# A cross-attention and routed-expert kernel: TensorE's batch loop as straight code, and the gate's sigmoid as a tanh

### Which function is being tuned?

```python
def feature_map(x): return jnp.where(x > 0, x + 1.0, jnp.exp(x))
n = layernorm(x)
q = n @ Wq.T;  gate = sigmoid(n @ Wg.T + bg)
k, v = split(ctx @ Wkv.T);  q, k = feature_map(q), feature_map(k)
kv_summary = einsum('bhsd,bhse->bhde', k, v);  k_sum = k.sum(axis=-2)
z = 1 / (einsum('bhld,bhd->bhl', q, k_sum) + 1e-6)
attn = einsum('bhld,bhde->bhle', q, kv_summary) * z
x = x + (attn * gate) @ Wo.T
n = layernorm(x)
w, sel = top_k(n @ Wr, 2);  w = softmax(w)
out = x + sum over the two experts e of  w_e * (n @ We[e] + be[e])
```

### What was edited?

PE's loop over the middle batches is a Python loop: its three passes stand one behind the other, with constants in place of registers. The other engines keep their loops. For the gate, sigmoid(x) = (1 + tanh(x/2)) / 2: ACT takes Tanh with a scale of 0.5, DVE multiplies (gate + 1) by the numerator, and the factor of 1/2 goes into the part of the mask that multiplies the numerator's summary (the columns for the sums of k keep 1.0).

```diff
-            link(nc.gpsimd.memset(mask[:, :], 1.0))
+            link(nc.gpsimd.memset(mask[:, 0:P], 0.5))
+            link(nc.gpsimd.memset(mask[:, P:CW], 1.0))
...
                         act.wait_ge(SEMS["biased"], nth("biased", b, i))
-                        nc.scalar.activation(gate[:, i, :], gate[:, i, :], ACT.Sigmoid).then_inc(SEMS["gate"], 1)
+                        nc.scalar.activation(gate[:, i, :], gate[:, i, :], ACT.Tanh, scale=0.5).then_inc(SEMS["gate"], 1)
...
                 dve.wait_ge(SEMS["gate"], nth("gate", b, t))
-                nc.vector.tensor_tensor(num[:, t % 2, :], num[:, t % 2, :], gate[:, t, :], ALU.mult).then_inc(SEMS["ag"], 1)
+                nc.vector.scalar_tensor_tensor(num[:, t % 2, :], gate[:, t, :], 1.0, num[:, t % 2, :], ALU.add, ALU.mult).then_inc(SEMS["ag"], 1)
...
             pe.wait_ge(w_low, 5 * KT)
-            with pe.Fori(0, B - 1) as b:
+            for b in range(B - 1):
                 queries(b)
                 keys(b + 1, b)
             queries(B - 1)
```

### What did one profiled run look like?

The page is one execution under the profiler, slowest core; times in us unless marked ns, Lnnn a source line. Parts: engine busy times, 40 slices in busy tenths (PEclk is TensorE's granted clock), DMA queues, the critical chain, the costliest instruction groups (busy, mean ns, idle before and its releaser), DMA issues.

```text
span 616.9 us, 12946 instructions
## 1 busy us (share of the span) xinstructions
PE 548.1 (89%) x4192; PEld 445.0 (72%) x4193; DVE 325.0 (53%) x857; ACT 197.6 (32%) x348; POOL 165.0 (27%) x193
## 2 busy tenths in 40 slices
PE   6999997999969999978999999994989999998850
PEld 4778786778758878867887887883767788786640
DVE  4453385366416736532663753773456644457653
ACT  5555322434514253442334444432211111111100
POOL 3014644303550131455022151001022000046413
PEclk9999998999979999997999999998899999999985
DMA  8813345612633062264105126859957568769956
GB/s 260 303 36 113 127 146 196 239 37 104 209 135 103 0 239 70 103 207 146 61 36 204 69 104 233 305 177 415 386 175 239 154 185 270 257 221 361 396 197 188
DMA packets 44451, 114.25 MB, mean 185 GB/s; under 512 B 4977, under 2 KB 4977, under 8 KB 43505
## 3 DMA queue, kind: packets, MB, share of 16 engines
q1 hardware_dynamic: 24240, 57.43, 27.8%
q0 software_dynamic: 11232, 39.85, 18.1%
q10 hardware_dynamic: 8928, 16.26, 6.9%
HBM read 66.86 MB, written 46.66 MB: 184 GB/s over the span
## 4 chain that ended last, share of the span: by engine, by line
PE 58%; DMA 11%; issue 7%; DVE 3%; SPq 3%; POOL 3%; ACT 2%; POOLq 0%; DVEq 0%; ACTq 0%
PE pj L1097 17%; PE pj L1099 16%; PE pj L1098 16%; DMA khat<-xs 5%; PE tp L1089 4%; PE tp L1164 3%; DMA out_dram<-wraw 1%; POOL aux L532 1%; PE kvb L1156 1%; PE pj L1184 1%; DMA wraw<-in_L_ffn_We_dram 1%; DMA we_halves<-aux 1%; SPq L365 1%; PE pj L1106 1%; DVE R L805 1%
## 5 line engine op out<-in xcount | busy, mean ns | idle before, releaser
L1097 PE MATMUL pj<-R 128*128 128x512 f32 x448 | 186.9, 417 | 24.6 <-issue 12.2
L1099 PE MATMUL pj<-R 128*128 128x512 f32 x448 | 178.3, 398 | 0.0
L1098 PE MATMUL pj<-R 128*128 128x512 f32 x448 | 177.7, 397 | 0.0
L1097 PEld LDWEIGHTS pj<-R 128*128 128x128 f32 x448 | 86.2, 192 | 43.0 <-issue 14.0
L1099 PEld LDWEIGHTS pj<-R 128*128 128x128 f32 x448 | 85.8, 191 | 19.5
L1098 PEld LDWEIGHTS pj<-R 128*128 128x128 f32 x448 | 86.6, 193 | 15.7
L1097 PE MATMUL pj<-R,aux 128*128 x184 | 77.2, 420 | 5.3 <-issue 4.1
L1099 PE MATMUL pj<-R,aux 128*128 x184 | 72.8, 395 | 0.0
L1098 PE MATMUL pj<-R,aux 128*128 x184 | 72.5, 394 | 0.0
L715 ACT CAST aux<-tp 128x512 fp32r<-128x512 f32 x46 | 26.9, 585 | 122.2 <-PE tp L1164 122.2
L870 DVE SCALAR_TENSOR_TENSOR khat<-buf,khat 128x512 f32<-128x512 f32 x32 | 28.4, 888 | 55.4 <-ACT buf L674 55.3
(11 more groups left out here) (160 smaller groups left out, 685.1 us busy)
## 6 DMA issues: line engine op xcount, KB each, us to landing
we_halves<-aux POOLq DMA_DIRECT2D x14, 1024.0 KB, 5.1
R<-we_halves SPq DMA_DIRECT2D x7, 2048.0 KB, 12.0
khat<-xs SPq DMA_DIRECT2D x46, 256.0 KB
wraw<-in_L_ffn_We_dram POOLq DMA_DIRECT2D x16, 512.0 KB, 6.4
buf<-in_ctx_dram SPq DMA_DIRECT2D x15, 512.0 KB, 3.6
y<-kvbd ACTq DMA_DIRECT2D x23, 256.0 KB
y<-zeros ACTq DMA_DIRECT2D x23, 256.0 KB
wraw<-in_x_dram SPq DMA_DIRECT2D x4, 1024.0 KB, 7.7
```

The source lines that it names most:

```text
L1097: nc.tensor.matmul(bank[:, :], s_hi(k), m_hi(k), start=(k == 0), stop=False)
L1098: nc.tensor.matmul(bank[:, :], s_hi(k), m_lo(k), start=False, stop=False)
L1099: last = nc.tensor.matmul(bank[:, :], s_lo(k), m_hi(k), start=False, stop=(k == KT - 1))
```

### How fast was the old version?

| | |
|---|---|
| time, median of 3 runs | 619.13 us (616.55 to 619.39) |
| the profiled execution's own time | 618.45 us |
| its span, first to last instruction | 616.9 us |
| busy: PE, DVE, ACT, POOL | 548.1, 325.0, 197.6, 165.0 us |
| mean granted clock of TensorE | 0.96 of full |
| data moved | 114.25 MB |

### What was expected?

TensorE was busy 548.1 of 616.9 us, so only its idle or slow-clock time could be won. 14.32 + 5.04 - 1.6 = 17.8 us gained; against the median of 619.13 that gave 601.4 us, range 597.5 to 607.

### Faster or slower?

The edit saved 2.9% of the run time.

The kernel after the change takes **600.19 us** (median of 8 runs, 597.61 to 602.03) against 617.66 us before (8 runs, 616.55 to 619.39): 0.971 of it, interval 0.969 to 0.973. Forecast were 601.4 us, from 597.5 to 607. Two more executions are on record, the profiled one and one of 603.86 us; with both the median is the same. In what follows one execution, 610.22 us of the kernel with straight code alone, ran in a slower state and is left out. The profiled execution took 599.6 us, with a span of 598.1 (before 616.9) and a mean granted clock of 0.973 (before 0.960).

What follows compares the result with a forecast made beforehand.

Steps and rivals of the forecast that it cites:

- Straight code, 14.32 us: PE's two loop back edges, KV to A: without the jumps they become like the exit, 2 x 7.16 us gained.
- the meeting: DVE's fourth L926, before A, slides into POOL's second pair (L530, L532): 1.6 us lost once, bounds none and twice.
- Loops left on ACT and DVE: Their back edges stay, covered by PE's four Q steps: nothing counted, at most some 2 us an edge.
- Tanh, 5.04 us: Start of each batch's keys: no table load, DVE's L870 goes before POOL's L532; 1.68 us gained, three times.
- The gate's product: DVE's L904 becomes (gate + 1) x num in one instruction: no cost, bounds 0.1 us either way.
- The memset: The mask's memset in two pieces on POOL at the start, one more short instruction: costs nothing.
- the back edges of ACT and DVE: Rival: ACT's or DVE's own back edge becomes the bound, up to 2 us an edge, 605.4 us; chance 0.10.
- the keys' gain: Rival: L870 comes 0.15 to 0.3 us too late for the gap ahead of L532, 606.4 us; chance 0.13.
- the "issue" gap: Rival: PE's gap at the edges is not the jump and stays; only the keys' 5.0 us won, 614; chance 0.04.
- Straight code came nowhere too late: Rival: written-out code stalls PE at 48 short-instruction places (KV, logit, prefix); 630 us at 0.6 us each; chance 0.03.

Runs made afterwards that it cites:

- straight code alone: The kernel before with PE's passes written out, the gate still a Sigmoid with its table loads; 605.52 us, 0.977 of the kernel before.
- Tanh alone: The changed kernel with PE's loop put back, keeping Tanh and the half in the mask; 613.5 us, 0.992 of the kernel before.
- the quiet queue: The changed kernel with PE's loop put back, POOL's loads of expert weights waiting until the first Q step is done; 606.35 us, 0.984 of the kernel before.
- the Q step: The changed kernel with PE looping again, its jump back between a batch's first and second Q step; 606.28 us, 0.983 of the kernel before.

### Why was the prediction right, and where it wasn't?

1. **Straight code, 14.32 us.** 7.15 at the first edge, and at the second the same but for the meeting: without it the second edge, too, takes 15.25 us from KV to A. The size was right; the step's words, that "the jump back costs 7.16 us", were not. It costs that at this place: 5.2 to 5.7 us more from KV to Q, which hang on the short KV steps ahead of the jump and on POOL's loads in the queue, and 1.4 to 2.0 us of slow clock. The same far jump costs 0.4 us behind the output projection, and a near one nothing. The sum came out because the change took the jump away where the rows had priced it; for another place the same price would have been wrong by most of it. Of the Trainium skill's rule (Runtime: NRT & Kernel Launch, "Instruction fetch mechanics"), that a taken branch out of the window of two pages forces a fetch before execution goes on, the trace shows the fetch, two pages a jump, and the near jump's freedom from it; it also shows that the work already issued covers part of the stall.
2. **Loops left on ACT and DVE, nothing.** Their first instructions behind the first edge start at 170.40 and 171.52 us, 3.05 and 4.17 behind PE's Q, each again just after what it waits for; the idle time ahead of them is now 3.83 and 3.55 us, so their own jumps cost no more than that. PE waits for neither. The upper bound of 2 us an edge was not needed.
3. **Tanh, 5.04 us** at the keys; 5.17 measured, by the mechanism named: DVE's product comes during POOL's cast, ends 0.54 us behind it (forecast 0.55), and is ahead of POOL's subtraction.
4. **The gate's product, nothing.** 691 to 694 ns in all 16 cases. The mean of 777 before came from one case of 2.06 us; the median was 692.
5. **The memset**: no wait shows it.
6. **The meeting, 1.6 us once.** It came once, at the second edge, as worked out, and cost 1.1. The term was too large by 0.5 us, for the most part because POOL's subtraction stood 0.34 us earlier against PE: 13.32 us behind KV, where the earlier trace rows gave 13.66. That it falls at the first edge in one experiment, at the second in others, fits margins of 0.1 and 0.2 us: the forecast of "once" was near a coin's fall.

What the prediction left out is the first batch's wait for POOL's scale, 4.08 us before and 5.30 after, from T c to T c 12.48 and 12.91 us. The difference of 0.4 us is no effect that can be told from scatter: in the seven experiments that keep this order of POOL's work the same stretch takes from 11.1 to 14.4 us. It was the next thing to win.

Of the rivals, the back edges of ACT and DVE didn't become the bound, the keys' gain was had, and the "issue" gap went. Straight code came nowhere too late: PE's KV, logit and prefix steps show no wait of that kind between 90 and 400 us, and fewer pages of instructions are fetched than with the loop, not more.

### What carries over to other kernels?

A far jump in PE's own loop, the only engine on which this was varied, cost what the work issued just ahead of it didn't cover: write the loop out, or turn it so that the jump stands behind long instructions and away from bulk DMA, which here gave the same time. A price read from the trace at one place belongs to that place, and a second place with the same instruction is the cheapest test of it. When POOL and DVE share a stage, look for POOL's long pair ahead of what the path needs, and reorder POOL's queue; here this, with POOL's loop written out, was worth another 8 us.

### What was not expected of the hardware?

- A page of instructions goes through the DMA engines like other transfers. With 92% of them busy with POOL's loads, the two pages of a jump (with Tanh alone, first edge) came only behind most of these and took 1.8 us each on average in place of 1.2.
- The pages' packets are not the whole gap. Where the view places the second page (166.7 us with Tanh alone, 165.4 with the quiet queue), even its whole duration of 2.1 or 1.4 us put behind that ends at 168.8 or 166.8, and PE went on at 170.81 and 168.48: some 2 us later. Behind the Q step it is the same: the view places both pages by 167.4 us, PE was busy until 168.8, and it went on only at 171.40. What is done in this time no view shows.
- A gap of 2.6 us was followed by about as much loss to the slow clock (1.7 us up to A) as one of 6 us (1.4 to 2.5 us, before and with Tanh alone). Behind the 2.56 us of the jump after one Q step the granted clock was 0.78 from 171.4 to 174.0 us and 0.89 in the next ten, though PE had no further gap in them.
